# Turning tanh(gap) in place of both routing weights, and a new order of pieces on three engines

**Profiler page.** How to read it: one execution, slowest core, us unless ns; L and a number is a source line. 1 busy time by engine, 2 the same in 40 slices (tenths; PEclk the granted TensorE clock), 3 DMA queues, 4 the chain that set the end, 5 groups by cost and what they waited for, 6 DMA issues and landing times.

```text
span 253.8 us, 5375 instructions; the slowest of 8 cores (251.7 to 253.8 us)
## 1 busy us (share of the span) xinstructions
PE 244.6 (96%) x1950; PEld 237.9 (94%) x1950; DVE 176.6 (70%) x395; ACT 148.4 (58%) x395; POOL 136.7 (54%) x148
## 2 busy tenths in 40 slices
PE   7999999999999999999999999996999999999994
PEld 7999999999999999999999999996999899999993
DVE  3457787777977778878977877889656675333374
ACT  2276898888887766866585682944255332222231
POOL 2345589988885624624445349648457833333320
PEclk9999999999999999999999999999899999999999
DMA  7999243264550000220200002024000001000001
GB/s 157 270 309 335 93 126 128 83 198 136 153 179 3 0 1 3 83 86 0 85 0 3 1 0 85 1 85 154 11 3 0 3 0 43 3 0 4 1 0 44
DMA packets 5787, 18.19 MB, mean 72 GB/s; under 512 B 896, under 2 KB 1408, under 8 KB 5632
## 3 DMA queue, kind: packets, MB, share of 16 engines
q1 hardware_dynamic: 5616, 17.84, 22.2%
q10 hardware_dynamic: 144, 0.00, 0.0%
HBM read 17.31 MB, written 0.52 MB: 70 GB/s over the span
## 4 chain that ended last, share of the span: by engine, by line
PE 69%; issue 9%; POOL 9%; DVE 7%; DMA 3%; ACT 1%; SPq 0%; POOLq 0%; DVEq 0%
PE ps_s L138 4%; PE ps_s L140 4%; PE ps_o L138 4%; PE ps_s L139 4%; PE ps_q L138 4%; PE ps_q L140 4%; PE ps_q L139 4%; PE ps_o L140 4%; PE ps_o L139 4%; PE ps_v L138 4%; PE ps_k L138 4%; PE ps_k L140 4%; PE ps_k L139 4%; DMA raw_chunk<-heads 3%; PE ps_v L140 3%
## 5 line engine op out<-in xcount | busy, mean ns | idle before, releaser
L1423 POOL TENSOR_TENSOR wsum_lo<-wsum,wsum_hi 128x256 fp32r<-128x256 f32 (+1 forms) x24 | 22.2, 927 | 38.3 <-ACT wsum_hi L883 38.3
L1095 DVE TENSOR_REDUCE negmax<-ps_s 128x2 f32<-128x512 f32 x32 | 21.9, 688 | 15.6 <-PE ps_s L140 15.4
L1446 POOL TENSOR_TENSOR first_weighted<-glu,weightT 128x256 f32<-128x256 f32 x14 | 10.5, 753 | 31.9 <-DVE glu L1228 31.9
L1414 POOL TENSOR_TENSOR qk_lo<-raw_chunk,qk_hi 128x512 fp32r<-128x512 f32 x16 | 20.7, 1296 | 10.7 <-ACT qk_hi L843 10.7
L883 ACT CAST wsum_hi<-wsum 128x256 fp32r<-128x256 f32 (+1 forms) x24 | 11.5, 478 | 23.1 <-DVE wsum L1110 23.0
L866 ACT ACTIVATE probs<-ps_s,negmax 128x256 f32<-128x256 f32 x48 | 22.5, 473 | 3.5 <-DVE negmax L1095 3.5
L1414 POOL TENSOR_TENSOR vo_lo<-raw_chunk,vo_hi 128x512 fp32r<-128x512 f32 x16 | 20.7, 1294 | 5.0 <-ACT vo_hi L843 5.0
L138 PE MATMUL ps_o<-values_hi,vo_hi 128*128 128x256 f32 x64 | 18.4, 287 | 0.3 <-POOL values_lo L1427 0.3
L138 PE MATMUL ps_s<-pair_hi 128*128 128x256 f32 x64 | 18.4, 287 | 0.0
L927 ACT CAST v_hi<-second_weighted 128x256 fp32r<-128x256 f32 x14 | 5.7, 406 | 21.7 <-POOL second_weighted L1446 20.4
L140 PE MATMUL ps_s<-pair_hi,pair_lo 128*128 128x256 f32 x64 | 18.1, 283 | 0.0
(11 more groups left out here) (291 smaller groups left out, 1020.4 us busy)
## 6 DMA issues: line engine op xcount, KB each, us to landing
raw_chunk<-heads SPq DMA_DIRECT2D x15, 512.0 KB, 5.7
raw_chunk<-ffn SPq DMA_DIRECT2D x12, 512.0 KB, 3.9
mod_rest_sb<-mod_rest SPq DMA_DIRECT2D x1, 1024.0 KB, 11.8
x_sb<-x_tok SPq DMA_DIRECT2D x2, 256.0 KB, 3.5
mod_first_sb<-mod_first SPq DMA_DIRECT2D x1, 512.0 KB, 6.8
raw_chunk<-heads SPq DMA_DIRECT2D x2, 256.0 KB, 8.7
x2T<-x_chan SPq DMA_DIRECT2D x1, 512.0 KB, 14.0
yT<-y_out SPq DMA_DIRECT2D x4, 128.0 KB, 1.8
```

The lines of the kernel that those rows point to most:

```text
L1095: nc.vector.tensor_reduce(negmax[:, j * QT:(j + 1) * QT], ps_s[j][:].rearrange("p (q s) -> p q s", q=QT), AX.X, ALU.max, negate=True).then ...
L1414: nc.gpsimd.tensor_tensor(lo, source, hi.bitcast(F32), ALU.subtract).then_inc(w_lo_ready, 1)
L1423: nc.gpsimd.tensor_tensor(wsum_lo[:, columns(i)], flat[:, columns(i)], wsum_hi[:, columns(i)].bitcast(F32), ALU.subtract).then_inc(wsum_lo ...
L1446: nc.gpsimd.tensor_tensor(target[:], glu[k][:], weightT[b][:, k, :], ALU.mult).then_inc(weighted[k], 1)
```

**Starting point.**

| what | value |
|---|---|
| time, median of 3 | 257.04 us (256.87 to 257.31) |
| the profiled execution's own time | 255.64 us |
| its span on the slowest core (1) | 253.8 us |
| spans of cores 0 to 7 | 251.7, 253.8, 252.7, 253.8, 252.3, 252.6, 253.2, 251.9 us |
| mean granted TensorE clock of cores 0 to 7 | 1.000, 0.993, 1.000, 0.993, 1.000, 1.000, 0.993, 1.000 |
| busy: PE, DVE, ACT, POOL | 96%, 70%, 58%, 54% of the span |
| TensorE busy in the page's 40 slices | 7999999999999999999999999996999999999994 |
| granted clock in the same slices, tenths | 9999999999999999999999999999999899999999 |

**Reference program.**

```python
rw, sel = jax.lax.top_k(softmax(x @ Wg.T), 2)
rw = rw / rw.sum(axis=-1, keepdims=True)
for k in range(2):                                  # both choices
    x1 = x @ W1.T + lora(A1, B1, sel[:, k])
    x3 = x @ W3.T + lora(A3, B3, sel[:, k])
    x2 = silu(x1) * x3                              # 896 wide
    out += (x2 @ W2.T + lora(A2, B2, sel[:, k])) * rw[:, k:k + 1]
```

**Change tried.**

- `turn_weights` turns the two columns of tanh(gap / 2), not the four columns of both weights; ScalarE makes both weights when it copies the turned columns out. VectorE's operations for the weights (`weights`) are gone, and the routing counts 14 steps, not 16.
- The two pieces of chunk 9 go from VectorE (tile 3) to GpSimd (tile 2, behind the low part of h2).
- In the second batch, `down_wide` of the first batch's last tile comes behind `up_first(b, 1)`. In the first batch `up_lora(b, 1, 1)` comes ahead of `up_first(b, 2)`.
- At the end the low parts of the last three tiles come first and their wide parts last (before: two tiles); the last tile's both-weighted value has a place of its own.

```diff
@@ -73,7 +73,7 @@
         CHUNKS_OF_STEP[step].append(LATE_CHUNKS[n] if kind == "l" else ({"h": "head", "f": "ffn"}[kind], n))
 AFTER_STEPS = [LATE_CHUNKS[n] for n in range(1, LATE)]
 AFTER_IN_TILE = {2: AFTER_STEPS[1:3], 3: AFTER_STEPS[3:4], 4: AFTER_STEPS[4:5], 5: AFTER_STEPS[5:6], 6: AFTER_STEPS[6:]}
-VECTOR_CHUNKS = AFTER_IN_TILE[2]
+VECTOR_CHUNKS, POOL_AFTER_H_LO = AFTER_STEPS[1:2], AFTER_STEPS[2:3]
 
 
 def last_use_of_place(n):
@@ -124,7 +124,7 @@
 MASK_ORDER = [[(0, 0), (1, 0), (0, 1), (1, 1)], [(0, 0), (0, 1), (1, 0), (1, 1)]]
 MASKED = [(q, w, k) for q in range(NB) for w, k in MASK_ORDER[q]]
 
-ROUTE = 16
+ROUTE = 14
 
 
 def at_least(eng, sem, value):
@@ -259,7 +259,7 @@
         top = [sb(f"top{k}", [P, QT]) for k in range(2)]
         best = [sb(f"best_rank{k}", [P, QT]) for k in range(2)]
         table_probe = sb("table_probe", [P, QT])
-        gap, tanh_gap, weight = sb("gap", [P, QT]), sb("tanh_gap", [P, QT]), sb("weight", [P, QT, 2])
+        gap, tanh_gap = sb("gap", [P, QT]), sb("tanh_gap", [P, QT])
         chosen = start.sb("chosen_by_rank", [P, QT, 2, ER], BF16)
         masks = [sb(f"masks{r}", [P, 2, ET, S], BF16) for r in range(NB)]
         maskT = [[masks[r][:, k] for k in range(2)] for r in range(NB)]
@@ -269,6 +269,7 @@
         v_places = [(ring, ring), (entry, work), (m, m)]
         v_hi = [[v_places[k][0].sb(f"v_hi{k}{i}", [P, S], F32R) for i in range(2)] for k in range(3)]
         v_lo = [[v_places[k][1].sb(f"v_lo{k}{i}", [P, S], F32R) for i in range(2)] for k in range(3)]
+        last_both = sb("v_hi2_last", [P, S], F32R), sb("v_lo2_last", [P, S], F32R)
         y_out = work.sb("y_out", [P, KT, S])
 
 
@@ -285,6 +286,12 @@
         def lora_bank(q, w):
 
             return (ps_q, ps_o[0])[w] if q == 0 else ps_p
+
+        def v_places_of(b, f, k):
+
+            if (b, f, k) == (NB - 1, FT - 1, 2):
+                return last_both
+            return v_hi[k][(f + b) % 2], v_lo[k][(f + b) % 2]
 
         def out_bank(b, o):
 
@@ -334,7 +341,7 @@
         weighted = [sem("weighted_first"), sem("weighted_second"), sem("weighted_both")]
         v_hi_ready = [sem(f"v_hi_ready{k}") for k in range(3)]
         v_lo_ready = [sem(f"v_lo_ready{k}") for k in range(3)]
-        down_ready = sem("down_ready")
+        down_ready, last_low_ready = sem("down_ready"), sem("down_low_of_last_free_ready")
         a2_ready, a2_masked, a2_added = sem("a2_ready"), sem("a2_masked"), sem("a2_added")
         a2_hi_ready, a2_lo_ready = sem("a2_hi_ready"), sem("a2_lo_ready")
         out_ready, y_ready, stored = sem("out_ready"), sem("y_ready"), sem("stored")
@@ -599,7 +606,7 @@
 
             def turn_masks(q):
 
-                pe.wait_ge(route, ROUTE * q + ROUTE - 2)
+                pe.wait_ge(route, ROUTE * (q + 1))
                 for k in range(2):
                     for e in range(ET):
                         for t in range(QT):
@@ -609,10 +616,9 @@
 
             def turn_weights(q):
                 pe.wait_ge(maskT_ready, 2 * q + 2)
-                pe.wait_ge(route, ROUTE * (q + 1))
-                for k in range(2):
-                    for t in range(QT):
-                        last = nc.tensor.transpose(ps_p[:, k * S + t * P:k * S + (t + 1) * P], weight[:, t, k:k + 1].broadcast_to([P, P]), ident[:])
+                pe.wait_ge(tanh_ready, q + 1)
+                for t in range(QT):
+                    last = nc.tensor.transpose(ps_p[:, t * P:(t + 1) * P], tanh_gap[:, t:t + 1].broadcast_to([P, P]), ident[:])
                 last.then_inc(weight_ready, 1)
 
             def lora_a(q, w):
@@ -683,23 +689,25 @@
 
                     pe.wait_ge(x2_ready, KT * NB)
                     at_least(pe, a2_added, ET * b)
-                i = (f + b) % 2
                 for k in range(2):
                     pe.wait_ge(v_lo_ready[k], FT * b + f + 1)
+                    hi, lo = v_places_of(b, f, k)
                     for e in range(ET):
-                        last = three_pass(nc, ps_a2[k][:, e * S:(e + 1) * S], *down_weights(f, e * P), v_hi[k][i][:], v_lo[k][i][:],
+                        last = three_pass(nc, ps_a2[k][:, e * S:(e + 1) * S], *down_weights(f, e * P), hi[:], lo[:],
                                           f == 0 and e == 0, f == FT - 1, skip_group_check=True)
                     if f == FT - 1:
                         last.then_inc(a2_ready, 1)
+                if (b, f) == (NB - 1, FT - 3):
+                    last.then_inc(last_low_ready, 1)
 
             def down_wide(b, f):
 
                 if f == 0:
                     at_least(pe, y_ready, KT * b)
-                i = (f + b) % 2
                 pe.wait_ge(v_lo_ready[2], FT * b + f + 1)
+                hi, lo = v_places_of(b, f, 2)
                 for o in range(KT):
-                    last = three_pass(nc, out_bank(b, o), *down_weights(f, ER + o * P), v_hi[2][i][:], v_lo[2][i][:],
+                    last = three_pass(nc, out_bank(b, o), *down_weights(f, ER + o * P), hi[:], lo[:],
                                       f == 0 and (o == 0 or b == NB - 1), False, skip_group_check=True)
                 last.then_inc(down_ready, 1)
 
@@ -774,15 +782,20 @@
                 q, before, after = b + 1, b > 0, b + 1 < NB
                 if before:
                     up_first(b, 0)
-                    down(b - 1, FT - 1)
+                    down_low(b - 1, FT - 1)
                     up_first(b, 1)
+                    down_wide(b - 1, FT - 1)
                 up_lora(b, 0, 1)
                 if before:
                     lora_down(b - 1)
                 if after:
                     turn_residual(q)
-                up_first(b, 2)
-                up_lora(b, 1, 1)
+                if before:
+                    up_first(b, 2)
+                    up_lora(b, 1, 1)
+                else:
+                    up_lora(b, 1, 1)
+                    up_first(b, 2)
                 if after:
                     turn_normalised(q)
                 down(b, 0)
@@ -807,14 +820,15 @@
                     lora_a(q, 1)
                 up_first(b, 6)
                 up_lora(b, 5, 1)
-                down(b, 4)
+                if after:
+                    down(b, 4)
                 up_lora(b, 6, 1)
                 if after:
                     down(b, 5)
-            down_low(NB - 1, FT - 2)
-            down_low(NB - 1, FT - 1)
-            down_wide(NB - 1, FT - 2)
-            down_wide(NB - 1, FT - 1)
+            for f in range(FT - 3, FT):
+                down_low(NB - 1, f)
+            for f in range(FT - 3, FT):
+                down_wide(NB - 1, f)
             lora_down(NB - 1)
 
 
@@ -906,7 +920,9 @@
 
             def copy_weights(q):
                 act.wait_ge(weight_ready, q + 1)
-                nc.scalar.copy(weightT[q][:].rearrange("p k s -> p (k s)"), ps_p[:]).then_inc(weightT_ready, 1)
+                for k, sign in enumerate((0.5, -0.5)):
+                    last = nc.scalar.activation(weightT[q][:, k, :], ps_p[:, 0:S], ACT.Copy, scale=sign, bias=0.5)
+                last.then_inc(weightT_ready, 1)
 
             def split_a_hi(q, order=range(4)):
                 for n in order:
@@ -923,8 +939,11 @@
                 src = (first_w[(f + b) % 2], second_w, both_w)[k]
                 act.wait_ge(weighted[k], FT * b + f + 1)
 
-                at_least(act, down_ready, FT * b + f - 1)
-                nc.scalar.copy(v_hi[k][(f + b) % 2][:], src[:]).then_inc(v_hi_ready[k], 1)
+                if (b, f) != (NB - 1, FT - 1):
+                    at_least(act, down_ready, FT * b + f - 1)
+                elif k < 2:
+                    act.wait_ge(last_low_ready, 1)
+                nc.scalar.copy(v_places_of(b, f, k)[0][:], src[:]).then_inc(v_hi_ready[k], 1)
 
             def split_a2_hi(b):
                 for e in range(ET):
@@ -1148,7 +1167,7 @@
                     nc.vector.tensor_scalar(xn[:, t, :], ps_p[:, t * D:(t + 1) * D], meanvar2[:, t, 0:1], rstd2[:, t:t + 1],
                                             ALU.subtract, ALU.mult).then_inc(xn2_ready, 1)
 
-            def routing(q, ops=range(ROUTE - 4)):
+            def routing(q, ops=range(ROUTE - 2)):
 
                 def over_experts(t):
                     return t[:].unsqueeze(2).broadcast_to([P, QT, EXPERTS])
@@ -1169,6 +1188,7 @@
                     elif what == 1:
                         nc.vector.tensor_tensor(equal[k][:], src[:], over_experts(top[k]), ALU.is_equal).then_inc(route, 1)
                         if k == 1:
+                            at_least(dve, tanh_ready, q)
                             nc.vector.tensor_tensor(gap[:], top[0][:], top[1][:], ALU.subtract).then_inc(gap_ready, 1)
                     elif what == 2:
                         nc.vector.tensor_tensor(ranked[k][:], equal[k][:], first_rank[:], ALU.mult).then_inc(route, 1)
@@ -1187,12 +1207,6 @@
                     nc.vector.tensor_copy(chosen[:, :, k, :].rearrange("p t (e r) -> p t e r", e=EXPERTS),
```

(20 more changed lines are left out.)

**Forecast.** TensorE, busy 96% of the span, was taken as the bound, with time only in its stops and lower clock. 2.06 + 0.62 + 1.7 + 0.4 + 0.3 = 5.1 us, less about 0.8, left 4.2: 252.9 us, range 251.5 to 254.7.

**Outcome.** Faster: a run takes 0.95% less time than it did.

The changed kernel took 254.18 us (median of 4 runs, 253.35 to 254.68) against 256.96 us before (256.41 to 257.31): a ratio of 0.9905, 95% interval 0.9877 to 0.9932, so 2.4 us by the ratio and 2.8 us by the medians. The forecast was 252.9 us. In some executions the cores of one half of the chip stand at a lower clock than the others; the ratios and intervals here are of the executions without that, the medians of all. The span of the slowest core fell from 253.8 to 251.9 us, and no core of the profiled execution has a mean granted clock under 1.000, where three stood at 0.993 before.

A forecast was written before the change was run, and what follows sets the result against it.

The forecast's parts named there:

- The stop of 2.06 us goes: Before the second batch's turning of the weights: TensorE's wait for VectorE, held by two weight pieces, disappears, 2.06 us.
- The lower clock behind the stop goes too, 1.7 us: From 175 to 185 us: the granted clock's fall, taken as brought on by TensorE's wait, disappears, 1.7 us.
- GpSimd has room for the pair; what needs the delayed multiply has slack: Routing: GpSimd, idle 1.63 and 2.16 us, takes two pieces, about 3 us; one multiply comes about 1.5 us later, harmlessly.
- About 0.8 us is given back where TensorE catches up with GpSimd's chain: After the gains: TensorE, now earlier, has to wait for GpSimd's chain, a loss of about 0.8 us.
- The reordering of the first batch fills 0.39 us, the end gains 0.3 us: First batch: the wait for glu is filled, 0.39 us; end: wide parts partly cover the 0.7 us a_lo wait, 0.3 us.
- Half of the transposes, 0.31 us in each batch: Turning of the weights: two tanh columns replace four transposes of 0.62 us, saving 0.31 us per batch.
- The sum: Whole kernel, slowest core: gains of 5.1 us less about 0.8 us given back, written as 4.2 us, so 252.9 us.

**Why the kernel became faster, and by less than forecast.**

The kernel went from 257.0 to 254.2 us. **The main cause is that TensorE no longer stops for 2.06 us ahead of the turning of the weights of the second batch, and that it does not fall to the lower clock behind that stop on some cores.** The first is worth 1.5 us after what was lost elsewhere (core 4, from the router to the last matmul: 85.1 us before, 83.6 us after), the second 1.5 us on the cores that set the time. Together that is 3.0 us. On core 1, one of the two slowest before, which had the fall, the same stretch went from 86.5 to 83.7 us, and the medians moved by 2.8 us. The slowest span fell by only 1.9 us in the profiled executions, since core 1 of the later one lost 1.0 us in a wait for `x_sb` at its very start, which the change does not touch.

- **"The stop of 2.06 us goes."** Right. What removed it is the turning of tanh(gap / 2). With the pair put back on VectorE and tanh turned, the stop stays away, and the stretch from the second batch's router to the last matmul takes 83.0 us. With the pair moved and the weights computed on VectorE again, the stop shrinks from 2.06 to 0.97 us, but the stretch takes 85.0 us, as without the move. TensorE waited because the weights stood in VectorE's queue behind two weight pieces (2.37 us), two low parts and `glu`; ScalarE had the tanh ready 4.2 us before the weights were turned. A part of this queue was itself waiting for GpSimd: one of the two low parts took 1.49 us and the other 0.41 us.
- **"The lower clock behind the stop goes too, 1.7 us."** Right in mechanism, 1.5 us in size. In the profiled executions of the six kernels, 15 of the 24 cores that stopped for 2.06 us or more had a fall of the clock right behind it, and none of the 24 that stopped for 0.98 us or less. In one execution of the changed kernel that was timed and not traced, one core of eight did stand at a mean of 0.993 with a span of 252.7 us; where its clock fell, and why, is open. The same stop left some cores at full clock in the same execution, so it does not force the fall; that it brings it on rests on this count. With the new orders alone, a core with the fall needed 74.92 us from the weights to the last matmul, one without it 73.44 us. Since the time is that of the slowest of eight cores, it pays this even when few fall.
- **"GpSimd has room for the pair; what needs the delayed multiply has slack."** Here the forecast failed, and it is the largest loss. The multiply did have slack: GpSimd still idled 0.70 us before it, waiting for `glu`. But GpSimd's idle time was not free: while the two pieces ran (3.16 us), VectorE's two low parts took 1.50 and 1.52 us instead of 0.41 us each, because each of them ended only 0.28 us behind the end of the GpSimd piece that ran beside it. `glu` behind them came 2.2 us later. Idle time of VectorE in the routing (0.48 us) and the time by which the chosen columns had been early for TensorE (0.49 us) swallowed 1.0 us of that, and the turning of the masks came 1.2 us later. A low part of 1.49 us beside two other GpSimd pieces stood in the trace of the kernel before. With two operations of the same size added to the kernel before, whose output nobody reads, the low parts took 1.25 us each and the stretch from the router to the masks grew from 7.3 to 8.0 us; with the pair taken back from GpSimd it is 7.3 us. `glu`, which reads one operand from PSUM, took 0.41 us also where it ran wholly beside a pair of GpSimd pieces, right behind a low part that took 1.51 us there. The Trainium skill, page "SBUF — State Buffer", section "Who interferes with whom", says that a VectorE instruction with two SBUF inputs contends with a GpSimd instruction that reads SBUF, and one with at most one SBUF input, outside VectorE's two-port modes, does not. The trace agrees for these two: 1.50 us against 0.41 us for the low parts, and 0.41 us for `glu` either way.
- **"About 0.8 us is given back where TensorE catches up with GpSimd's chain."** This did not happen. No wait of that kind appeared behind the stop; the wait for a wide part's low value was 0.5 us before and after. The 1.2 us were lost ahead of it, through VectorE. That the 0.8 us set aside covered most of them is luck.
- **"The reordering of the first batch fills 0.39 us, the end gains 0.3 us."** Neither came. With the orders alone, no stage changed by more than 0.17 us. The forecast counted the waits that were filled and not the next one on the same chain. In the first batch the wait for `glu` turned into one of 0.4 us for `xn`, the normalised residual: the residual was turned, normalised and turned back along a chain through VectorE and GpSimd that took 5.3 us before and after. At the end TensorE waited 0.56 us for the low part of the last tile's second weighted value, instead of 0.70 us for `a_lo`, which VectorE starts 3.1 us later in the same queue.
- **"Half of the transposes, 0.31 us in each batch."** Two took 0.38 us where four took 0.62 us, so 0.24 us. In the first batch that became a longer wait for `a_lo` (0.29 us) and gained nothing; in the second it was kept.
- **The sum.** The terms of the forecast, 5.1 us less 0.8 us, leave 4.3 us, not the 4.2 us written; 2.8 us came. The clock was counted 0.2 us too high, the transposes 0.4 us and the two reorders together 0.5 us, and the loss through VectorE was 1.2 us where 0.8 us stood for another wait.

Worth by part, on core 4 from the router on: tanh instead of weights 1.9 us with the pair on VectorE (84.91 to 83.02 us), moving the pair a loss of 0.56 us beside it (83.02 to 83.58 us), the orders 0.2 us. With the pair put back, 0.5 of the 0.6 us by which the stage behind the weights is longer are lost at the late low parts. What stays open is the last 0.1 us, and whether the kernel without the moved pair is also faster in time.

**What to carry to other kernels.**

When TensorE waits for a tiny value, look at what stands ahead of it in the producer's queue before moving the heavy work: here reading the result one operation earlier took the queue out of the path, and moving the heavy work as well cost time. Before moving work to an idle GpSimd, look at what VectorE does in that stretch. A VectorE operation with both operands in SBUF waited here for the running GpSimd piece to end, and so did one with a single small SBUF operand; the price of a move is up to the rest of the running piece for each of them. Operations that last 1.49 us where their like take 0.41 us show the places in the trace before the change. A reorder that fills a wait pays only if the chain behind the next wait gets shorter too, and on several cores a stop should be priced with the clock that may fall behind it on the slowest one.

**What the runs showed of the hardware beyond that.**

Even an operation on 128x2 elements with one SBUF operand is caught: VectorE's two weight operations took 0.97 us beside GpSimd's pieces and 0.22 us without them, and the first of them ended 0.03 us behind the end of a piece. After a stop of 2.06 us the granted clock was at the lower level (1.2 of 2.4 GHz) for 3.4 us on some cores and stayed at full speed on others of the same execution; from the weights to the last matmul these differ by 1.5 us.
